# Moving the value projection of a banded-attention unit to the last step of the unit before it

## The diff under test

The value projection of unit u + 1 is issued in the last step of unit u, right behind the transposition of the maxima, where it had been issued in step 1 of its own unit. The projection of unit 0 stays in step 1. The value tiles `vx_hi` and `vx_lo` have three buffers by turns where they had two, and GpSimd clears them whole at the start.

```diff
--- before.py
+++ after.py
@@ -61,6 +61,7 @@
 SPLIT_VE = 12
 SM_ROW, SM_REV, SM_TOK, SM_DUMP, SM_FLAT, SM = 0, 4, 12, 28, 60, 92
 LAG = 3
+VBUF = 3
 BIG = -1.0e30
 SCALE = float(HD) ** -0.5
 EPS = 1e-5
@@ -169,8 +170,8 @@
         q3 = sb("q3", [KR, NG, S], FP16, actx)
         k3 = sb("k3", [KR, 2, NG, SP], FP16, actx)
         qx = sb("qx", [KR, 2, NG, UB, HG * QB], FP16, actx)
-        vx_hi = sb("vx_hi", [P, 2, 4 * NG, OC], FP16, actx)
-        vx_lo = sb("vx_lo", [P, 2, 4 * NG, OC], FP16, actx)
+        vx_hi = sb("vx_hi", [P, VBUF, 4 * NG, OC], FP16, actx)
+        vx_lo = sb("vx_lo", [P, VBUF, 4 * NG, OC], FP16, actx)
         p32 = sb("p32", [P, 2, 512], F32, actx)
         p_hi = sb("p_hi", [P, 2, 512], FP16, actx)
         p_lo = sb("p_lo", [P, 2, 512], FP16, actx)
@@ -575,8 +576,8 @@
                     act.wait_ge(spare_filled, count(what, i))
                     act.wait_ge(zeroed, 19)
                     v = mb((what, i))[:, :].rearrange("p (a c) -> p a c", c=32)
-                    act.activation(vx_hi[0:64, i % 2, :, 0:32], v[0:64], ACT.Copy).then_inc(vx_hi_done, 1)
-                    act.activation(vx_hi[64:128, i % 2, :, 32:64], v[64:128], ACT.Copy).then_inc(vx_hi_done, 1)
+                    act.activation(vx_hi[0:64, i % VBUF, :, 0:32], v[0:64], ACT.Copy).then_inc(vx_hi_done, 1)
+                    act.activation(vx_hi[64:128, i % VBUF, :, 32:64], v[64:128], ACT.Copy).then_inc(vx_hi_done, 1)
 
             def merged_high(u):
 
@@ -726,7 +727,7 @@
                     ve.wait_ge(vx_hi_done, 2 * i + 2)
                     for k in range(2):
                         rows_, cols = slice(64 * k, 64 * k + 64), slice(32 * k, 32 * k + 32)
-                        ins = ve.tensor_tensor(vx_lo[rows_, i % 2, :, cols], v[rows_], vx_hi[rows_, i % 2, :, cols], ALU.subtract)
+                        ins = ve.tensor_tensor(vx_lo[rows_, i % VBUF, :, cols], v[rows_], vx_hi[rows_, i % VBUF, :, cols], ALU.subtract)
                     ins.then_inc(spare_free, 1)
 
             def expand(u, half):
@@ -1008,7 +1009,7 @@
                 for g in range(NG):
                     o = o_bank[n % 2][:, g * OC:(g + 1) * OC]
                     hi, lo = p_hi[:, n % 2, g * P:(g + 1) * P], p_lo[:, n % 2, g * P:(g + 1) * P]
-                    vh, vl = vx_hi[:, u % 2, j * NG + g, :], vx_lo[:, u % 2, j * NG + g, :]
+                    vh, vl = vx_hi[:, u % VBUF, j * NG + g, :], vx_lo[:, u % VBUF, j * NG + g, :]
                     pe.matmul(o, hi, vh, start=True, stop=False)
                     pe.matmul(o, hi, vl, start=False, stop=False)
                     mm = pe.matmul(o, lo, vh, start=False, stop=True)
@@ -1179,10 +1180,12 @@
 
     if u < NU and j == 0 and u % 2 == 0 and u // 2 + 1 < B:
         uses.append(("xT", u // 2 + 1))
-    if u < NU and j == 1:
-        uses.append(("V", u))
+    if s == 1:
+        uses.append(("V", 0))
     if u < NU and j == SPU - 1:
         uses.append(("mT", u))
+        if u + 1 < NU:
+            uses.append(("V", u + 1))
     if 0 <= u - 2 < NU and j == 2:
         uses.append(("WO", u - 2))
     if u < NU and u % 2 == 0 and u // 2 + 1 < B and j in (1, 2):
```

## The program it belongs to

```python
def attention(x, Wq, bq, Wk, bk, Wv, bv, Wo, bo):          # x: 4 x 512 x 128
    q = (x @ Wq + bq).reshape(B, S, nh, hd)
    k = (x @ Wk + bk).reshape(B, S, nh, hd)
    v = (x @ Wv + bv).reshape(B, S, nh, hd)
    scores = jnp.einsum('bqhd,bkhd->bhqk', q, k) / jnp.sqrt(hd)
    band = jnp.abs(idx[:, None] - idx[None, :]) <= 16
    attn = jax.nn.softmax(jnp.where(band, scores, -jnp.inf), axis=-1)
    out = jnp.einsum('bhqk,bkhd->bqhd', attn, v).reshape(B, S, H)
    return out @ Wo + bo

x = layernorm(x + attention(x, ...))
# gate: two experts of eight for each token, softmax of the two logits
# dispatch: each expert takes its first 320 tokens
h = silu(disp @ W1) * (disp @ W2)
x = layernorm(x + combine(h @ W3))
```

## Where the time went without the edit

| what | value |
|---|---|
| time, median of 3 runs (lowest to highest) | 288.17 us (287.43 to 288.51) |
| the profiled execution: its own time, and the span of its records | 286.11 us, 284.3 us |
| mean granted TensorE clock | 0.69 |
| VectorE (DVE) busy | 203.4 us, 72% |
| TensorE (PE) matmuls busy | 176.8 us, 62% |
| GpSimd (POOL) busy | 150.9 us, 53% |
| ScalarE (ACT) busy | 127.6 us, 45% |
| chain that ended last, by engine | DVE 32%, issue 21%, POOL 18%, PE 10%, DMA 8%, ACT 4% |

### One profiled run, no edit

The page is one execution under the profiler, slowest core; times in us unless marked ns, Lnnn a source line. Parts: engine busy times, 40 slices in busy tenths (PEclk is TensorE's granted clock), DMA queues, the critical chain, the costliest instruction groups (busy, mean ns, idle before and its releaser), DMA issues.

```text
span 284.3 us, 5090 instructions
## 1 busy us (share of the span) xinstructions
PE 176.8 (62%) x1680; PEld 137.4 (48%) x1680; DVE 203.4 (72%) x649; ACT 127.6 (45%) x261; POOL 150.9 (53%) x203
## 2 busy tenths in 40 slices
PE   1348969779795796979665522003399999991000
PEld 1024637457563574757454411003299999980000
DVE  1336498998999989998989864843966777771382
ACT  3225665836465363746333201930146666550034
POOL 8036343633274752578345676889901453347382
PEclk9999577955559575555955555555569999996555
DMA  6368499857002590001000010113001111001744
GB/s 178 123 194 222 149 271 335 259 144 247 0 25 80 132 306 21 3 9 30 11 30 20 19 53 25 39 36 95 0 1 29 52 56 55 24 23 42 213 108 126
DMA packets 30249, 26.90 MB, mean 95 GB/s; under 512 B 2704, under 2 KB 26512, under 8 KB 30096
## 3 DMA queue, kind: packets, MB, share of 16 engines
q1 hardware_dynamic: 26160, 22.09, 26.5%
q0 software_dynamic: 1792, 3.44, 3.7%
q10 hardware_dynamic: 2272, 1.05, 1.3%
HBM read 16.84 MB, written 11.06 MB: 98 GB/s over the span
## 4 chain that ended last, share of the span: by engine, by line
DVE 32%; issue 21%; POOL 18%; PE 10%; DMA 8%; ACT 4%; SPq 3%; ACTq 1%; POOLq 0%; DVEq 0%
POOL returned L548 8%; POOL dispatched L500 7%; DVE oc L755 5%; DVE nmax L836 3%; DVE ret L900 3%; DVE vx_lo L729 2%; SPq L363 2%; DVE qx L736 2%; DMA y<-returned 2%; DVE x2a L877 2%; DVE qk_lo L722 1%; DMA qk_bias<-w_proj 1%; PE s_bank L969 1%; PE s_bank L975 1%; PE t_bank L995 1%
## 5 line engine op out<-in xcount | busy, mean ns | idle before, releaser
L320 POOL TENSOR_TENSOR p_lo<-p,p_hi 128x512 f16<-128x512 f32 x21 | 24.3, 1160 | 30.8 <-ACT p_hi L622 26.5
L548 POOL DMA_INDIRECT returned<-ye,ret x24 | 22.6, 940 | 34.1 <-DVE ye L909 28.9
L621 ACT ACTIVATE p<-t_bank 128x512 f32<-128x512 f32 x32 | 19.0, 592 | 38.3 <-PE t_bank L995 38.2
L755 DVE TENSOR_TENSOR oc<-o_bank,rden 32x64 f32<-32x64 f32 x128 | 28.0, 219 | 1.6
L990 PE MATMUL t_bank<-mT,aux 96*128 96x128 bf16 x128 | 18.2, 291 | 14.3 <-DVE mT L833 14.3
L836 DVE TENSOR_REDUCE nmax<-s_bank 128x8 f32<-128x512 f32 x32 | 21.8, 685 | 5.5 <-PE s_bank L975 5.0
L665 ACT ACTIVATE gate<-s_bank 128x320 f32<-128x320 f32 x32 | 14.0, 437 | 23.2 <-PE t_bank L1129 23.2
L919 DVE TENSOR_TENSOR h<-gate,t_bank 128x320 f32<-128x320 f32 x32 | 15.4, 483 | 12.6 <-ACT gate L665 12.6
L465 POOL TENSOR_SCALAR qx<-q,f32c 96x512 f16<-96x512 f16 x24 | 16.8, 707 | 12.7 <-DMA q<-qk_parts 12.5
L969 PE MATMUL s_bank<-half 32*128 32x512 bf16 x32 | 16.8, 525 | 9.7 <-DMA k<-qk_parts 7.6
L1012 PE MATMUL o_bank<-vx_hi,p_hi 128*128 128x66 f16 x128 | 21.5, 232 | 1.4 <-DVE p_lo L320 1.1
(11 more groups left out here) (153 smaller groups left out, 607.8 us busy)
## 6 DMA issues: line engine op xcount, KB each, us to landing
w_raw<-W SPq DMA_DIRECT2D x24, 256.0 KB, 5.3
qk_parts<-qk_hi SPq DMA_DIRECT2D x8, 256.0 KB, 2.2
returned<-zero SPq DMA_DIRECT2D x1, 2048.0 KB, 13.8
y<-returned SPq DMA_DIRECT2D x8, 256.0 KB, 4.5
q<-qk_parts SPq DMA_DIRECT2D x12, 128.0 KB, 2.8
k<-qk_parts SPq DMA_DIRECT2D x12, 128.0 KB, 2.9
dispatched<-c_disp SPq DMA_DIRECT2D x1, 1300.0 KB, 7.7
xe<-dispatched SPq DMA_DIRECT2D x8, 130.0 KB, 2.2
```

Of the source, the lines that this page charges most:

```text
L320: engine.tensor_tensor(p_lo[:, n % 2, :], p32[:, n % 2, :], p_hi[:, n % 2, :], ALU.subtract).then_inc(p_lo_done[n % 2], 1)
L548: gp.indirect_dma_start(back, bass.IndirectOffsetOnAxis(ap=ret[0:n, e % 4, j:j + 1], axis=0), ye[0:n, e % 2, j, :], None).then_inc(returne ...
L755: ins = ve.tensor_tensor(oc[lanes, u % 2, first:second + 1:second - first], num, rden[lanes, n % 2].unsqueeze(3).to_broadcast([QB, 2, NG, ...
```

## Forecast, written ahead of the run

The prediction took VectorE to bound the kernel in the attention units. It summed 288.2 - 4.3 (waits for values removed) + 1.5 (scores delayed) = 285.4 us, with a range of 283.2 to 288.4 us.

## Timing with the edit

Run time went up by 0.53%.

The change made the kernel slower: 289.48 us median (287.26 to 290.73, 20 runs) against 288.1 us (286.66 to 289.43, 20 runs) before, a ratio of 1.0053 with a 95% interval of 1.0038 to 1.0068. The forecast was 285.4 us.

A forecast was written before the change was run, and what follows sets the result against it.

The forecast's parts named there:

- VectorE waits 6.0 us for the high part of the values: Attention units: VectorE's largest idle item, six waits totalling 6.0 us before it could subtract.
- 4.3 us of it can go: Unit boundaries: the wait for the high part falls away, except unit 0's 1.68 us, leaving 4.3 us saved.
- about 1.5 us comes back as waits for scores in the first units: First units: VectorE waits 5.0 us for scores in three; the earlier projection delays scores, costing about 1.5 us.
- the forecast of 2.8 us: Whole kernel: the net saving in 288.2 - 4.3 + 1.5 = 285.4 us.
- The projection fits where TensorE waits for the copy of the maxima: Unit boundary: 12 matmuls of about 1.4 us land in TensorE's 1.56 us idle, starting once a bank frees at 92.86.
- the scores behind it start about 1 us late: Unit boundary: the first scores with keys in the rows start about 1 us later than 94.97.
- the values are ready when VectorE gets there: Unit boundary: projection ends near 94.3, ScalarE's two copies near 95.5, just when VectorE arrives, so no wait.
- VectorE is then busy with the values that it would have handled later: Unit boundary: while scores start late, VectorE handles the values, 1.4 us moved from step 2 to step 0.
- step 1 gives TensorE its time back: Step 1 of a unit: without the projection there, TensorE regains its 1.4 us.
- The change moves no work off VectorE: Attention units: VectorE keeps all its work; only 1.4 us of it moves, from step 2 to step 0.
- Clearing larger value tiles is free: Kernel start: the larger clearing falls in GpSimd's idle time; no term in the sum.
- The strongest way to slower: All seven boundaries: projection's bank wait delays scores 1.4 us each against 4.3 saved, giving 293.7 us; any slower outcome 0.16.

## Review

### Why the prediction was wrong

The main cause of the measured outcome is an order on VectorE that the change made. The low part of the values, 1.4 us, moved to step 0 of a unit (a unit is 256 queries, worked through in four steps) and there stands ahead of the low part of the exponentials, for which TensorE's output of step 1 waits, and behind that output all the scores that VectorE then needs. With the exponentials put ahead of the values, and nothing else altered, the changed kernel took 285.96 us in place of 289.48 us and was faster than the kernel before (ratio 0.9929, 0.9900 to 0.9958). VectorE's split of the maxima was held up less by GpSimd in that run as well, so it doesn't settle the cause alone. With GpSimd made to wait in both kernels until VectorE has split the maxima, the same other order took the changed kernel from 285.69 to 280.88 us, and the kernel before only from 284.79 to 283.84 us.

Point by point, where "seven units" is the stretch from the first to the last copy of the transposed maxima on VectorE:

- *VectorE waits 6.0 us for the high part of the values, 4.3 us of it can go, about 1.5 us comes back as waits for scores in the first units.* Both terms were off. In the changed kernel as it stands 1.2 us of that wait went (6.0 to 4.8 us), and the wait for the scores fell as well (5.0 to 3.7 us). With the exponentials ahead of the values on VectorE, and GpSimd made to wait for the split of the maxima, in both kernels, 2.3 us of the wait for the high part went over seven units (4.8 to 2.5 us), what stayed lies at the first two boundaries, and the wait for the scores fell by 1.0 us (2.3 to 1.3 us). The change is then worth 3.0 us (283.84 to 280.88 us), or 2.5 us by the ratios to the kernel before on the same chip. That this is near the forecast of 2.8 us is luck: one term was too large, the other had the wrong sign.
- *The projection fits where TensorE waits for the copy of the maxima, limited by a bank; the scores behind it start about 1 us late; the values are ready when VectorE gets there.* The place was right: TensorE's waits for that copy, 9.6 us over seven units before, are gone. At the boundary that the forecast looked at, VectorE had no wait for the values; at the first three it had. The scores there started 0.95 us later than before, but by luck: the copy came 0.83 us later itself, and the projection held the scores up by about 0.1 us.
- *VectorE is then busy with the values that it would have handled later, and step 1 gives TensorE its time back.* This step failed. It counted the 1.4 us on VectorE as moved at no cost and didn't ask who waits for the instruction that they now precede. TensorE waited 6.9 us over seven units for the low part of the exponentials, in four pieces of up to 3.0 us; in the whole execution it was 8.1 us, where before it was 1.1 us. VectorE's idle time over seven units then fell by 0.6 us only (12.82 to 12.25 us).
- *The change moves no work off VectorE.* True by instruction, but not by time: the same 335 instructions of seven units took 104.82 us after and 102.21 us before. The two small instructions that split the maxima were held up while GpSimd worked, and went from 4.5 to 8.4 us. This term was missing. It isn't the main cause: with GpSimd made to wait for the split, both kernels gain (287.81 to 284.79 us before, 289.48 to 285.69 us after), and the change still saves nothing, 0.9 us the slower by the medians. By these medians the further stretching of the split is worth about 0.5 us of the outcome (1.4 - 0.9; 0.8 us by the ratios), and the order on VectorE the rest and the gain of 3.0 us that was lost. The two aren't quite apart: in its late place the low part of the exponentials was stretched as well, once to 1.56 us in place of 0.69 us. Of the 5.0 us that the other order gained over seven units, with GpSimd's wait in place, 3.1 us was idle time of VectorE and 1.9 us shorter instructions.
- *Clearing larger value tiles is free.* Shown: with the three buffers alone the kernel took 287.94 us against 287.81 us.
- *The strongest way to slower: the projection's own wait for a bank holds up TensorE's queue.* That wait is there, 1.8 + 1.8 us in the trace, but the version that runs in 280.88 us keeps 4.3 us of it (3.2 + 1.1 us), so it isn't what made the change slower.

The granted TensorE clock doesn't account for the outcome. Executions of the changed kernel at a mean granted clock of 0.71 to 0.72 took 290.4 to 290.5 us, near the upper end of those at a lower clock (287.3 to 290.7 us). With the other order and GpSimd's wait, executions at 0.655 and 0.661 took 281.01 and 280.60 us, where with GpSimd's wait alone those at 0.641 to 0.672 took 285.32 to 286.09 us.

The two edits together gain 8.6 us on the changed kernel, and each alone 3.8 and 3.5 us. The excess over the sum, 1.3 us, isn't clear of noise (0.9 us by the ratios, and the interval of the version with both is about 1.8 us to either side), so whether they help each other stays open.

### What to carry to other kernels

When work is moved to an earlier place in an engine's in-order queue, ask which instructions it now precedes, and which engine waits for each; the engine that gains the work isn't the one that shows the loss. A wait that is removed pays only if the next input of that engine isn't late as well, so follow the chain one step past the wait. And where an engine's busy time rises with the same instructions, look for an instruction many times its usual length and for the one on another engine that ends with it.

### What the runs showed of the hardware

VectorE's instructions that were stretched have all their operands in SBUF; the low part of the values (`vx_lo`), which reads PSUM, kept its length (a mean of 685 to 687 ns in the kernels before and after and in the five with an added wait or another order). In the changed kernel an instruction of the split of the maxima, 128x32 with two inputs in SBUF, took 1.96 us once, where 0.19 us is usual. It sat through two GpSimd instructions, an indirect DMA and a subtraction, with 0.04 us between them, and didn't get in between. Instructions with one input were stretched too: a cast of the maxima took 1.62 us in place of 0.18 us, and in the kernel before an expansion took 2.17 us in place of 0.30 us. GpSimd's subtraction had a median of 1.15 us before and after, and lost little (1.41 us at most). The Trainium skill, "SBUF — State Buffer", section "Who interferes with whom", states that a VectorE instruction with two SBUF inputs contends with a GpSimd instruction that reads SBUF, and that the later one blocks. The trace agrees in part: VectorE's instruction began at 124.92 us, while the indirect DMA ran, and ended at 126.88 us, within 0.06 us of the subtraction's end. But the subtraction began at 125.65 us by the trace, 0.73 us after VectorE's instruction, and yet it was VectorE's that waited.

Between the kernel before and the one with three value buffers alone the granted TensorE clock differed, and the length of most units didn't. The sixth of the seven units with three buffers alone, and then in the kernel before (the clock is the third number from the end):

```profile
113.26:128.73 15.47, 11.27 (x165) 8.55 (x165) 14.70 (x50) 8.37 (x15) 9.27 (x16) 0.72 0.02 6
```

```profile
112.08:127.55 15.47, 13.95 (x165) 10.23 (x165) 14.69 (x51) 8.37 (x15) 9.28 (x16) 0.50 0.02 6
```

It took 15.47 us in both, at a mean granted clock of 0.72 and at 0.50, the lower of the two levels (1.2 GHz): in this unit, where VectorE was busy for 14.7 us, TensorE's clock doesn't show. Of the seven only the second differed by more than 0.02 us between these two kernels, 16.76 us at 0.70 and 16.04 us at 0.82; whether the clock did that is not shown.
